# Reordering one pipelined turn: two weighings and GpSimd's logit products change turns, TensorE projects a later chunk before it sums values

## What was changed

Four things move; no arithmetic is added.

1. TensorE transposes and projects chunk k+3 before it sums chunk k's values; before, after it.
2. GpSimd computes the third dilation's logit products of chunk k+1 late in turn k, into a buffer of their own (`plast`); before, at the start of turn k+1, into `prod`.
3. The third weighing (q = 2) of a chunk leaves the end of VectorE's turn and stands in the next turn's scores, after the first dilation's products; the fourth (q = 3) stands after the second dilation's products. Before, the fourth stood after the first dilation's reduction.
4. GpSimd's value products take over the wait for the summed values of the chunk before.

```diff
         def logit_products(eng, k, i):
             u = ap_of(uv[:, bass.ds(k * CH + HALO, 1), D * i:D * i + 1], [[2 * ND * D, CH], [0, KW], [1, D]])
-            return eng.tensor_tensor(products(i), u, window(D, zall, k * CH, i, 0), ALU.mult)
+            out = products(i) if i < ND - 1 else plast[:, :].rearrange("p (t k d) -> p t k d", t=CH, k=KW)
+            return eng.tensor_tensor(out, u, window(D, zall, k * CH, i, 0), ALU.mult)
...
+            def last_products(k):
+                if k > 0:
+                    pool.wait_ge(sm_ready, k)
+                pool.wait_ge(uv_saved, upto(k, 2) * CH)
+                apart(pool, zs_ready, upto(k, 3), True)
+                logit_products(pool, k, ND - 1).then_inc(sp_ready, 1)
+
             def turn(k):
-                if has(k, 0, NCH - 1):
-                    if has(k, 1, NCH):
-                        pool.wait_ge(av_done, k)
-                    pool.wait_ge(uv_saved, upto(k, 2) * CH)
-                    apart(pool, zs_ready, upto(k, 3), True)
-                    logit_products(pool, k, ND - 1).then_inc(sp_ready, 1)
+                if k == 0:
+                    last_products(0)
                 if has(k, 3, NCH + 2):
                     summed(k - 3)
                 if has(k, 0, NCH - 4):
                     norm1(k + 3)
                 if has(k, 0, NCH - 1):
                     pool.wait_ge(uv_saved, upto(k, 3) * CH)
                     apart(pool, at_ready, k + 1, True)
+                    if has(k, 1, NCH):
+                        pool.wait_ge(av_done, k)
                     value_products(pool, k, ND - 1).then_inc(apl_ready, 1)
+                if has(k, 0, NCH - 2):
+                    last_products(k + 1)
...
                 if ex_:
                     turned(k - 2, 1)
                     experts(k - 2, 2)
-                if now:
-                    add_values(k)
                 if n1:
                     transpose1(k + 3)
                     project(k + 3, range(CH))
+                if now:
+                    add_values(k)
                 if ex_:
                     turned(k - 2, 2)
                     experts(k - 2, 3)
...
                 for i in range(ND):
                     if i < ND - 1:
-                        after(own.add(logit_products(dve, k, i)))
+                        t = own.add(logit_products(dve, k, i))
+                        if k > 2:
+                            weigh(k - 3, 2 + i)
+                        after(t)
+                        t = own.add(dve.tensor_reduce(lg[:, :, KW * i:KW * i + KW], products(i), AX.X, ALU.add))
                     else:
                         dve.wait_ge(sp_ready, k + 1)
-                    t = own.add(dve.tensor_reduce(lg[:, :, KW * i:KW * i + KW], products(i), AX.X, ALU.add))
-                    if i == 0 and k > 2:
-                        weigh(k - 3, 3)
+                        t = own.add(dve.tensor_reduce(lg[:, :, KW * i:KW * i + KW],
+                                                      plast[:, :].rearrange("p (t k d) -> p t k d", t=CH, k=KW),
+                                                      AX.X, ALU.add))
...
                 if now:
                     stats2(k)
-                if ex_:
-                    weigh(k - 2, 2)
```

More of the change, by code:

```diff
@@ L192, in build @@
         prod = late(CH * ND * KW * D)
+        plast = sb("plast", [P, CH * KW * D])
         lg = sb("lg", [P, CH, ND * KW])
@@ L1286, in turn @@
                 elif k > 2:
+                    weigh(k - 3, 2)
                     weigh(k - 3, 3)
```

## What the kernel has to compute

```python
h = concat([tok(x), txt(x_txt)], axis=1)          # (64, 96, 64)
xn = layernorm(h)
for i, d in enumerate((1, 2, 3)):                  # three dilations, three keys each
    q, k, v = split(xn @ Wqkv[i], 3)
    attn = softmax(einsum('bnc,bnkc->bnk', q, window(k, d)) * scale)
    outs.append(einsum('bnk,bnkc->bnc', attn, window(v, d)))
h = h + mean(outs) @ Wproj + bproj
xn = layernorm(layernorm(h)) * gamma + beta
w = softmax(top2(xn @ Wr + br))                    # two of eight experts have a weight
h = h + sum_e (gelu(xn @ W1[e] + b1[e]) @ W2[e] + b2[e]) * w[e]
```

## Baseline

| What | Measured |
|---|---|
| median of three executions | 490.99 us |
| the profiled execution, its span | 490.77 us, 488.9 us |
| busy: TensorE, VectorE, GpSimd, ScalarE | 362.9, 275.3, 222.3, 194.4 us |
| chain that ended last, by engine | TensorE 41%, VectorE 34%, GpSimd 8%, ScalarE 7% |
| summing one chunk's values, 18 matmuls (turn at 347 us) | 4.15 us |
| two transposes of chunk k+3 (the same turn) | 0.38 us |
| projecting chunk k+3, first matmul at 353.10 us | ends at 355.87 us |
| statistics after the values (VectorE, the same turn) | 352.56 to 354.20 us |
| the two GELUs before that turn's third expert bias on ScalarE | 348.08 to 349.32 us |

### One profiled run, no edit

The page is one execution under the profiler, slowest core; times in us unless marked ns, Lnnn a source line. Parts: engine busy times, 40 slices in busy tenths (PEclk is TensorE's granted clock), DMA queues, the critical chain, the costliest instruction groups (busy, mean ns, idle before and its releaser), DMA issues.

```text
span 488.9 us, 7173 instructions
## 1 busy us (share of the span) xinstructions
PE 362.9 (74%) x2484; PEld 229.7 (47%) x2484; DVE 275.3 (56%) x860; ACT 194.4 (40%) x406; POOL 222.3 (45%) x254
## 2 busy tenths in 40 slices
PE   2999978887673365488787878787887877868872
PEld 2988457787663124254343525252535342424320
DVE  1114134557644145867586777777786879695321
ACT  0200312233231442348464555556464625252651
POOL 6701001543463343634556474738383828181432
PEclk9999999688965556679999999999999999898997
DMA  6700223422000000000000000000000000000000
GB/s 241 221 1 1 80 96 154 162 84 82 3 1 0 1 0 0 1 0 1 1 11 1 13 0 13 1 11 1 11 1 12 0 12 1 11 0 12 12 5 16
DMA packets 7943, 15.60 MB, mean 32 GB/s; under 512 B 4004, under 2 KB 6052, under 8 KB 7396
## 3 DMA queue, kind: packets, MB, share of 16 engines
q1 hardware_dynamic: 5698, 14.59, 8.7%
q10 hardware_dynamic: 1698, 0.43, 0.4%
q0 software_dynamic: 512, 0.13, 0.2%
HBM read 13.51 MB, written 1.64 MB: 31 GB/s over the span
## 4 chain that ended last, share of the span: by engine, by line
PE 41%; DVE 34%; POOL 8%; issue 7%; ACT 7%; DMA 1%; SPq 0%; POOLq 0%; DVEq 0%; ACTq 0%
PE PS L727 37%; DVE img L356 7%; DVE lg L1175 6%; POOL rt L444 5%; DVE img L360 5%; DVE img L1260 3%; PE PS L944 2%; POOL rt L442 2%; ACT reg L634 1%; DVE reg L1096 1%; DVE ss L1113 1%; DMA img<-in_img 1%; ACT img L664 1%; ACT zall L641 1%; DVE at L1192 1%
## 5 line engine op out<-in xcount | busy, mean ns | idle before, releaser
L664 ACT ACTIVATE img<-PS,b 128x512 f32<-128x512 f32 x96 | 60.4, 681 | 24.5 <-PE PS L727 24.4
L727 PE MATMUL PS<-z2T,w1g 64*128 64x512 f32 x192 | 54.5, 640 | 17.7 <-ACT img L664 17.7
L727 PE MATMUL PS<-img,w 128*64 128x512 f32 x192 | 52.2, 622 | 16.2 <-DVE img L1260 16.2
L727 PE MATMUL PS<-img,ident 128*128 128x256 f32 x216 | 57.2, 426 | 6.3 <-DVE img L360 4.5
L475 POOL TENSOR_SCALAR nm<-mm 128x4 f32<-128x4 f32 x24 | 6.6, 273 | 112.8 <-DVE mm L1217 99.1
L727 PEld LDWEIGHTS PS<-img,ident 128*128 128x128 f32 x216 | 45.4, 216 | 22.9 <-issue 14.2
L1260 DVE TENSOR_TENSOR img<-PS,wf 128x512 f32<-128x512 f32 x48 | 32.8, 684 | 29.0 <-PE PS L944 29.0
L672 ACT ACTIVATE img<-PS,b2c 128x512 f32<-128x512 f32 x48 | 32.9, 685 | 30.4 <-PE PS L727 30.4
L442 POOL TENSOR_SCALAR rt<-ss 128x8 f32<-128x8 f32 (+2 forms) x24 | 8.2, 342 | 78.4 <-DVE ss L1113 77.2
L944 PE MATMUL PS<-ident,img 128*128 128x128 f32 x192 | 31.3, 286 | 13.8 <-ACT img L672 13.8
L356 DVE TENSOR_TENSOR img<-reg,zall 128x768 f32<-128x768 f32 x24 | 37.3, 1553 | 6.9 <-ACT zall L641 6.9
(11 more groups left out here) (161 smaller groups left out, 682.3 us busy)
## 6 DMA issues: line engine op xcount, KB each, us to landing
img<-in_img SPq DMA_DIRECT2D x4, 1024.0 KB, 8.8
ids<-idrows SPq DMA_DIRECT2D x4, 960.0 KB, 4.3
zall<-idrows SPq DMA_DIRECT2D x4, 960.0 KB, 5.5
out<-hall SPq DMA_DIRECT2D x24, 64.0 KB, 2.0
w<-in_w SPq DMA_DIRECT2D x3, 256.0 KB
idg<-in_ids,tok POOLq DMA_INDIRECT x16
wqkvT<-in_wqkvT ACTq DMA_DIRECT2D x1, 144.0 KB
wbd<-in_wemb ACTq DMA_DIRECT2D x8, 2.0 KB
```

What stands on the lines that cost most here:

```text
L664: act.activation(hT[:, e % NHT, :, :], PS[:, 2 + e % 2, :].rearrange("p (t n) -> p t n", t=CH), ACT.Gelu, bias=b1[:, e:e + 1]).then_inc(h_ ...
L727: return pe.matmul(out, lhsT, rhs, start=start, stop=stop, skip_group_check=True)
```

## Measured

The changed kernel takes 520.47 us (median of four executions, 519.17 to 521.92) against 491.31 us: a ratio of 1.06, 95% interval 1.0568 to 1.0633. It is 6% slower, some 29 us.

A forecast was written before the change was run, and what follows sets the result against it. It took a chain of waits alternating between TensorE and VectorE, 23.55 us a turn, as the bound. Seven full turns add 8 us, filling turns 2, three last turns gain 1.2 each: about 6.5 us longer, 497.5 us, range 487 to 505.

The forecast's parts named there:

- the projection would stand between the values and the next scores: TensorE in repeated turns: projection ahead of values delays the scores, waiting for ScalarE's copy behind the expert bias ending at 349.89 us.
- The prediction's net of about 1.1 us more per turn: Full turns that project (chunks 5 to 11): later scores less VectorE's gain, about 1.1 us longer each, 8 us over seven.
- Its two terms: Repeated turn: TensorE's stretch to the scores 1.95 us later, against VectorE's 1.47 us gain less 0.6 us for the weighing.
- 1.95 was forecast: TensorE's stretch from 347.26 us: bias, copy, projection, values and statistics, some 11.8 us against 9.84, so 1.95 us later.
- 1.47 less 0.6 was forecast: VectorE's part of the turn: first products 1.47 us shorter, less 0.6 us for the weighing now inside the scores.
- The projection was put at about 2.8 us and the values at 4.15 us: Two items in the sum for TensorE's stretch after ScalarE's copy, totalling with the others some 11.8 us.
- The filling turns: The two turns while the pipeline fills: claimed to lose perhaps 2 us.
- 1.47 us a turn from GpSimd's products moving out of VectorE's way: VectorE's first products: 2.42 us beside GpSimd's, 0.95 when begun alone; GpSimd's a turn ahead gives 1.47 us.
- The three turns after the last projection: Last turns, without projection: claimed to gain about 1.2 us each.
- The rival the prediction named: Projection's lead hidden by ScalarE's early copy, GpSimd blocking VectorE less: 0.7 us in 12 turns, 482.5 us; over 1% faster 0.18.

## Review

### Why the prediction was wrong

The prediction was 497.5 us, range 487 to 505; the kernel took 520.47.

**The main cause.** One part of the change made the whole loss: TensorE transposes and projects chunk k+3 before it sums chunk k's values. With that order undone and all else kept the kernel took 476.81 us, 14 us faster than before the change; with it, 520.47. The spans differ by 42.2 us. The starts of a chunk's statistics, a mark in every turn of the traces, split that: 15.4 us up to chunk 2, by when the pipeline has filled; 14.1 us from TensorE's lower clock in the six turns from chunk 2 to chunk 8 (27.12 us a turn in the changed kernel, 24.77 with TensorE's new wait filled with useless work, which kept the clock up); 15.0 us from the order at the full clock in those turns (24.77 against 22.27 with the old order); and 2.3 us given back at the end.

**Slower, and why: right in direction and mechanism.** The prediction said that the projection would stand between the values and the next scores, and wait there for ScalarE's copy of the transposes behind an expert bias. The trace shows that wait, 1.49 us a turn. The prediction's net of about 1.1 us more per turn was right at the full clock: with eight useless transposes in that wait, which kept the clock at 1.00, the turn took 24.77 us, 1.18 us over the 23.59 before. Its two terms were both somewhat too large, and the errors cancel in part. From that turn's first matmuls to VectorE's next products that run took 11.47 us against 9.84, so 1.63 us later where 1.95 was forecast; the rest of the turn, VectorE's part, became 0.41 us shorter (13.30 against 13.71) where 1.47 less 0.6 was forecast. The first products of that run:

```profile
351.37 0.93 DVE L358 TENSOR_TENSOR img<-reg,zall 128x768 f32<-128x768 f32 x1
```

**The step that failed: every term was taken at the old clock.** The projection was put at about 2.8 us and the values at 4.15 us, as measured before, at a granted clock of 1.00. A new wait of TensorE was added to the sum, but not what the wait does to the matmuls behind it. In the changed kernel TensorE waits 1.64 us for a weighing, works for some 1.45 us, and waits another 1.49 us; in that second wait the clock falls to 0.50. The first half of the projection then takes 1.70 instead of 0.97 us and the values 5.19 instead of 4.15. The turn grew by 3.5 us, not by 1.1. That the low clock costs this time, and is not only a sign of waiting, is shown in two ways, both with the clock back at 1.00: filling the wait with work brought 520.47 to 506.16 us, and shortening it by 1.03 us with early copies on ScalarE shortened the turn by 3.36 us (500.06 us in all).

The Trainium skill's page "TensorE: Matmul & The Clock Gate" (Part 1: The HAM clock gate, What's actually happening) has a table of two states of that clock, 1.2 and 2.4 GHz, set by how busy TensorE has lately been. The trace agrees: its stretches stand at 0.50 and 1.00, with mixtures where a stretch holds both.

**The filling turns were mis-sized: 11.6 us, not 2.** The prediction put the two filling turns, 0 and 1, at perhaps 2 us together, without a sum of its own. There the chunk to be projected isn't normalized early. Two timelines of TensorE in turn 0, the kernel before and then the changed one (start us, us, engine, line, operation, [idle before]):

```profile
188.91 5.94 PE L727 MATMUL PS<-img,ident 128*128 128x256 f32 x18 [4.52 <-DVE img L360]
```

```profile
190.06 0.66 PE L901 MATMUL PS<-ident,zall 128*128 128x128 f32 x2 [6.05 <-ACT zall L650]
...
195.35 4.94 PE L736 MATMUL PS<-img,ident 128*128 128x256 f32 x18
```

The stretch of that projection in the changed kernel:

```profile
191.18:195.35 4.17, 3.61 (x9) 1.39 (x9) 0.00 (x0) 1.14 (x3) 1.18 (x1) 0.50 0.00 0
```

Before, the values started as soon as VectorE's products were there, and the normalization was done beside them. Afterwards TensorE first waited for normalized rows, until 1.15 us after the old start of the values, and then transposed and projected for 5.29 us, at a clock of 0.50; the values started 6.4 us later. Chunk 0's statistics came 5.4 us late, turn 1 added 6.1 us, and turn 2, which the prediction counted with the repeated turns at 1.1 us, 2.9 us. With the old order in turns 0 and 1 alone, the kernel took 511.2 us, 9.3 us less; a part of the loss then fell in turn 2, where the new order began and the clock fell.

**The gains were real, and in part larger than thought.** The prediction expected 1.47 us a turn from GpSimd's products moving out of VectorE's way; VectorE's first products went from 2.42 to 0.93 us, 1.49 less. The Trainium skill's page "SBUF — State Buffer" (SBUF: two separate sides) says that a GpSimd instruction that reads SBUF and a VectorE one with two SBUF inputs exclude each other for a whole instruction. The trace agrees: where GpSimd's products began at 345.83 us, a VectorE instruction of two inputs that takes 0.18 us in the kernel before took 1.80. The three turns after the last projection were put at 3.6 us of gain and gave 7.3; with the old order put back they gave some 5, and the new order alone in the kernel before gave none, so most of this gain is the other parts'. Against the forecast the clock cost some 14 us and the turns up to chunk 2 some 11 us more, and the end gave some 4 us more back: that is the miss.

**The rival the prediction named** was the same change coming out faster, at 482.5 us, with the projection's wait hidden and each turn 0.7 us shorter. With early copies on ScalarE the projection waited 0.46 us, as before the change; still the turn was 0.17 us longer than before (23.76 against 23.59), chunk 2 came 14.8 us late, and the kernel took 500.06 us. Of the kernels run, only the one with the old order (476.81 us) came under 482.5.

What stays open is why the kernel before with the new TensorE order alone, at 553.2 us in one run, lost even more: 7.0 us a turn over the kernel before, where the order costs 4.85 us a turn on top of the rest of the change. Its clock was 0.83 over a turn where the changed kernel has 0.88, and its values took 6.45 us where the changed kernel's took 5.19, but what sets that difference wasn't tried.

### What to carry to other kernels

When a change puts a wait in front of TensorE, price the matmuls behind it at both levels of its clock, not only the wait; here a new wait of 1.49 us came with a lower clock that cost 2.35 us a turn. Before work for a later chunk is put ahead of work for the present one, ask whether anything waits for the present one, and reckon the filling turns by themselves: here the later chunk's inputs came last there. A change made of several parts can hide a gain of 3% behind one part that loses 9%: time each part by itself.

### What the runs showed of the hardware that was not expected

Work without use made a kernel faster: 56 transposes that nothing reads, eight in a turn and 1.04 us for the eight, brought 14.3 us.

The same wait doesn't lower the clock every time. In turn 2 of the changed kernel TensorE waited the same 1.49 us and the clock stayed at 1.00, with the projection's first half at 0.92 us; a turn later it fell within the projection, and in the turns after that inside the wait. Before the change, a wait of 1.44 us for the weighing, with only short ones behind it (0.46 and 0.56 us, around the projection), left the clock at 1.00 throughout the repeated turns.
